# Transformer block on 8 cores: the last head pair, the residual, the second layer norm, the FFN and the output in two halves of 256 tokens, with gated weights and token-major products

**Profile.** One profiled execution on the slowest core, in us unless ns is written; L12 is line 12 of the kernel. 1 busy time (PEld: TensorE's weight loads), 2 busy tenths in 40 slices (PEclk: granted clock), 3 DMA queues, 4 the chain that ended last, 5 costly groups with the idle time before them and its releaser, 6 DMA issues.

```text
span 140.9 us, 3538 instructions; the slowest of 8 cores (138.2 to 141.0 us)
## 1 busy us (share of the span) xinstructions
PE 130.1 (92%) x1328; PEld 72.3 (51%) x1331; DVE 110.1 (78%) x233; ACT 79.9 (57%) x213; POOL 84.5 (60%) x105
## 2 busy tenths in 40 slices
PE   6999999989999984999999999999889999999970
PEld 2433344644664653556557566465466983344420
DVE  0877959999999992999999999964777768895430
ACT  4236568846775780777778668545737213664520
POOL 1326056975698696389779949849886995000000
PEclk9999999999999999999999999999999999999996
DMA  4895699938949879924672953850000000000002
GB/s 103 207 202 179 145 193 218 194 86 193 163 126 194 264 165 191 297 26 99 133 109 56 180 113 72 159 112 1 0 5 0 5 0 0 0 0 0 5 0 77
DMA packets 10946, 15.04 MB, mean 107 GB/s; under 512 B 1392, under 2 KB 7568, under 8 KB 10928
## 3 DMA queue, kind: packets, MB, share of 16 engines
q1 hardware_dynamic: 10640, 14.57, 47.7%
q10 hardware_dynamic: 288, 0.23, 0.8%
HBM read 8.06 MB, written 0.43 MB: 60 GB/s over the span
## 4 chain that ended last, share of the span: by engine, by line
PE 80%; DVE 10%; ACT 3%; issue 3%; POOL 1%; DVEq 0%; POOLq 0%; ACTq 0%
PE twin L1246 10%; PE twin L1257 8%; PE twin L1226 6%; PE twin L1284 5%; PE twin L1119 5%; PE twin L1286 5%; PE twin L1285 5%; PE twin L1335 3%; PE twin L1326 3%; PE twin L1160 2%; PE twin L1508 2%; PE twin L1494 2%; PE twin L1510 2%; PE twin L1497 2%; PE twin L1495 2%
## 5 line engine op out<-in xcount | busy, mean ns | idle before, releaser
L546 POOL TENSOR_TENSOR probs_lo<-probs 128x512 f16<-128x512 f32 x62 | 63.1, 1041 | 16.5 <-DVE probs L950 16.5
L940 DVE TENSOR_REDUCE row_max<-twin 128x2 f32<-128x1024 f32 x28 | 34.2, 1221 | 6.2 <-PE twin L1226 5.5
L662 ACT ACTIVATE probs<-twin 128x294 f32<-128x294 f32 (+1 forms) x64 | 23.1, 360 | 15.4 <-PE twin L1257 12.7
L950 DVE TENSOR_TENSOR probs<-twin,exp_bias 128x218 f32<-128x218 f32 (+1 forms) x64 | 27.9, 444 | 3.6 <-ACT twin L664 3.6
L664 ACT ACTIVATE twin<-twin 128x218 f32<-128x218 f32 (+1 forms) x64 | 26.1, 408 | 0.0
L1286 PE MATMUL twin<-v_hi,probs_lo 128*128 128x65 f16 x240 | 23.4, 193 | 2.2 <-issue 2.2
L1246 PE MATMUL twin<-op_a 128*128 128x512 f16 x64 | 24.5, 382 | 0.7 <-DVE probs L950 0.7
L1284 PEld LDWEIGHTS twin<-v_hi,probs 128*128 128x128 bf16 x240 | 21.9, 97 | 6.2 <-issue 3.8
L1257 PE MATMUL twin<-op_b 73*128 73x512 f16 x64 | 24.4, 381 | 0.0
L1284 PE MATMUL twin<-v_hi,probs 128*128 128x65 f16 x240 | 23.5, 194 | 0.0
L1285 PE MATMUL twin<-v_lo,probs 128*128 128x64 f16 x240 | 23.4, 193 | 0.0
(11 more groups left out here) (162 smaller groups left out, 230.2 us busy)
## 6 DMA issues: line engine op xcount, KB each, us to landing
op_a<-parts SPq DMA_DIRECT2D x32, 128.0 KB, 2.5
exp_bias<-bias_scratch SPq DMA_DIRECT2D x8, 384.0 KB, 5.6
op_b<-parts SPq DMA_DIRECT2D x16, 128.0 KB, 2.5
w_raw<-in_w SPq DMA_DIRECT2D x7, 256.0 KB, 6.9
w_raw<-in_w SPq DMA_DIRECT2D x2, 768.0 KB, 4.7
x<-in_x SPq DMA_DIRECT2D x1, 256.0 KB, 3.8
w_raw<-in_w SPq DMA_DIRECT2D x2, 128.0 KB, 6.1
wmod<-in_wmod SPq DMA_DIRECT2D x1, 256.0 KB, 8.8
```

Of the source, the lines that this page charges most:

```text
L546: pool.tensor_tensor(probs_lo[:, o:o + S], probs[:, o:o + S], probs[:, o:o + S].bitcast(BF16)[:, 1:2 * S:2], ALU.subtract).then_inc(lo_poo ...
L662: act.activation(probs[:, o + q0:o + q1], st_bank(n, hh, kt)[:, q0:q1], ACT.Exp)
L940: dve.reduce_max(row_max[:, t:t + TPB + 1:TPB], ROUGH[:, :].rearrange("p (h c) -> p h c", c=S), AXX).then_inc(top_done, 2)
L950: dve.tensor_tensor(probs[:, o + q0:o + q1], st_bank(n, hh, kt)[:, q0:q1], exp_bias[:, g2 - c0:g2 - c0 - (q1 - q0):-1], ALU.mult).then_inc ...
```

**Starting point.**

| what | value |
|---|---|
| time, median of 3 runs | 143.69 us (143.28 to 144.01) |
| the profiled execution's own time | 142.8 us |
| span of its slowest core (core 2) | 141.0 us |
| spans of the 8 cores | 138.2 to 141.0 us |
| mean granted TensorE clock of the cores | 0.992 to 1.000 |
| PE busy | 130.3 us (92%) |
| DVE busy | 110.1 us (78%) |
| POOL busy | 84.7 us (60%) |
| ACT busy | 79.9 us (57%) |
| share of PE in the chain that ended last | 79% |

**Computes.**

```python
# per batch element: x is 512 x 128; mod gives shift, scale and gate vectors of 128
ga = (2 * (ga >= 0) - 1) * jnp.maximum(jnp.abs(ga), 0.25)      # gb likewise
h = _layernorm(x) * (1 + ca) + sa
x = x + ga * attention(h)          # 16 heads of 64, scores + relative bias, softmax, @ Wo
h = _layernorm(x) * (1 + cb) + sb
top1 = argmax(h @ gate_w.T)        # 2 routed experts, one chosen for each token
routed = sum_e (relu((h * (top1 == e)) @ w1[e] + b1[e]) @ w2[e] + b2[e])
shared = relu(h @ sw1 + sb1) @ sw2 + sb2                       # hidden size 512
x = x + gb * (routed + shared)
```

**Patch.**

- The last pair (7) is done in two halves of 256 queries. A unit is two key tiles x 256 queries in one bank; 8 units take the place of 8 tiles. Each half of the attention has its own normalisation, turn and output product.
- All eight pairs add their output product into the residual's banks token-major (128 tokens x 128 features per product); the feature-major product, its scaled copy and its four turns are gone. The turned contexts of all pairs are kept.
- The gates are computed by DVE in the head, spread over the partitions by one product, and POOL multiplies Wo and the FFN's second weights by them in place. The second layer norm of half 0 runs between attention products and the FFN's first products of half 0; that of half 1 runs among the FFN's products of half 0. The two stretches of idle matmuls beside the second layer norm are gone.
- The FFN is 24 chunks of 128 hidden units x 256 tokens. Its second product is token-major into the residual's bank: six products of 128 columns per chunk instead of three of 512 columns per old chunk. The scaled copy and the four turns at the end are gone; the kept residual, with the gated bias, is added at once.
- The FFN weights come in six transfers of 256 KB. POOL splits four of the six blocks between the probabilities of pairs 2 to 6, one ahead of the last pair, one behind it.
- In the pairs before the last, some operations change places in the order of their engine.

```diff
-        ctxT = sb("ctxT", [P, S])
-        ctx_kept = sb("ctx_kept", [P, (PAIRS - 2) * S])
-        attn_T = sb("attn_T", [P, S])
+        ctxT = sb("ctxT", [P, PAIRS * S])
...
-        CTX_BANKS = (bank[2], bank[0])
-        RESID_BANKS = (bank[4], bank[5])
-        GATE_BANK, MOE_BANK = WOUT, PV
-        UP_BANKS = (bank[0], bank[1], bank[2])
-        MOE_BACK = (TURN, bank[2])
-        LN_BANKS = ((bank[0], bank[1]), (TURN, bank[2]))
+        RESID_BANKS = (PROJ, bank[4])
+        LAST_PV = (PV, bank[5])
+        UP_BANKS = (bank[2], bank[0], bank[1])
+        GATE_BANKS = (PV, bank[5])
+        LN_BANKS = ((bank[0], bank[1]), (bank[1], TURN))
...
-                if it == 1:
-                    sp.dma_start(w_raw[:, W1:W2], ins["w"][:, W1:W2]).then_inc(ffn_in[0], 16)
-                if it == 2:
-                    sp.dma_start(w_raw[:, W2:WCOLS], ins["w"][:, W2:WCOLS]).then_inc(ffn_in[1], 16)
+                if 1 <= it < 1 + FFN_BLOCKS:
+                    load_ffn(it - 1)
...
+            def ffn_gated(k):
+                o = W1 + FFN_ORDER[k] * PAIR_COLS
+                block = w_raw[:, o:o + PAIR_COLS].rearrange("p (a c) -> p a c", c=P)
+                pool.wait_ge(ffn_in[k], 16)
+                pool.wait_ge(rows_done, 1)
+                pool.tensor_tensor(block, block, gate_row(1, PAIR_COLS // P), ALU.mult).then_inc(w2_gated, 1)
...
+            def out_weights_gated(n):
+                for i in (n, n + 1):
+                    pool.wait_ge(*pair_loaded(i, WO))
+                pool.wait_ge(rows_done, 1)
+                weights = w_raw[:, n * PAIR_COLS:(n + 2) * PAIR_COLS].rearrange("p (n c) -> p n c", n=2)[:, :, WO:WO + P]
+                pool.tensor_tensor(weights, weights, gate_row(0, 2), ALU.mult).then_inc(wo_gated, 1)
...
+                if 2 <= it < 6:
+                    out_weights_gated(2 * it - 4)
                 if it + 3 < PAIRS:
                     pair_weights_lo(it + 3)
+                lo(it, 0, 0)
                 lo(it, 0, 1)
                 lo(it, 0, 2)
+                if it == 4:
+                    gate_difference()
                 lo(it, 0, 3)
                 lo(it, 1, 0)
+                if it in (3, 5):
+                    ffn_gated(it - 2)
                 lo(it, 1, 1)
+                if it in (2, 4, 6):
+                    ffn_weights_lo(max(it - 3, 0))
                 lo(it, 1, 2)
-                if it == 4:
-                    gate_difference()
                 lo(it, 1, 3)
+                if it in (4, 6):
+                    ffn_weights_lo(it - 2)
+            gate_weights_lo()
             lo(LAST - 1, 0, 0)
+            ffn_weights_lo(max(3, 0))
             lo(LAST - 1, 0, 1)
             lo(LAST - 1, 0, 2)
             lo(LAST - 1, 0, 3)
@@ -602,19 +646,18 @@
             lo(LAST - 1, 1, 1)
             lo(LAST - 1, 1, 2)
             lo(LAST - 1, 1, 3)
-            ffn_weights_lo(0)
-            lo(LAST, 0, 0)
-            lo(LAST, 0, 1)
-            lo(LAST, 0, 2)
-            lo(LAST, 0, 3)
-            lo(LAST, 1, 0)
-            lo(LAST, 1, 2)
-            expert_constants()
-            for k in range(1, FFN_BLOCKS - 1):
-                ffn_weights_lo(k)
-            inverse_std(1)
-            for k in range(FFN_BLOCKS - 1, FFN_BLOCKS):
-                ffn_weights_lo(k)
+            ffn_weights_lo(4)
+            ffn_gated(5)
+            lo_unit(0)
+            lo_unit(1)
+            lo_unit(2)
+            lo_unit(3)
+            lo_unit(4)
+            lo_unit(5)
+            lo_unit(6)
+            inverse_std(1, 0)
+            ffn_weights_lo(5)
+            inverse_std(1, 1)
...
+            def gate_diagonals():
                 act.wait_ge(gates_ready, 1)
-                act.activation(gate_diag[:, :], ident, ACT.Copy, scale=gates[:, 0:1]).then_inc(diag_done, 1)
+                for k, scale in enumerate((gates[:, 0:1], gates[:, 1:2], b2g[:, 0:1])):
+                    mm = act.activation(gate_diag[:, k * P:k * P + P], ident, ACT.Copy, scale=scale)
+                mm.then_inc(diag_done, 1)
+            def gate_rows_out():
+                act.wait_ge(spread_gate, 1)
+                act.activation(gate_rows[:, :], TURN[:, 0:3 * P], ACT.Copy).then_inc(rows_done, 1)
...
+            def relu(i):
+                half, c = i // CHUNKS, i % CHUNKS
+                b, o = (2, 0, 1)[c // HC] * HC + c % HC, (i % 8) * S // 2
+                act.wait_ge(up_done, i + 1)
+                if i >= 8:
+                    act.wait_ge(down_done, i - 7)
+                    act.wait_ge(hid_lo_done, i - 7)
+                act.activation(hid[:, o:o + S // 2], UP_BANKS[i % 3][:, 0:S // 2], ACT.Relu,
+                               bias=b1T[:, b:b + 1]).then_inc(hid_done, 1)
...
-            act.wait_ge(down_done, CHUNKS)
-            for half in HALVES:
-                act.activation(moe_T[:, half], MOE_BANK[:, half], ACT.Identity, bias=b2g[:, 0:1],
-                               scale=gates[:, 1:2]).then_inc(moe_done, 1)
...
+            def keep_rows(half):
+                dve.tensor_tensor(x[:, HALVES[half]].rearrange("p (t c) -> p t c", c=P),
+                                  RESID_BANKS[half][:, HALVES[half]].rearrange("p (t c) -> p t c", c=P),
+                                  gate_row(2, 2), ALU.add).then_inc(x_kept, 1)
+            def rows_out(half):
+                dve.wait_ge(down_done, CHUNKS * (half + 1))
+                dve.wait_ge(x_kept, half + 1)
+                dve.tensor_tensor(x[:, HALVES[half]], x[:, HALVES[half]], RESID_BANKS[half][:, HALVES[half]],
+                                  ALU.add).then_inc(y_done, 1)
...
+            gates_from_mod()
...
+            lo_unit(7)
+            row_stats(1, 0)
+            row_mean_var(1, 0)
+            add_eps(1, 0)
+            last_reciprocals(1, 0)
+            last_normalise(1, 0)
+            normalise_rows(1, 0)
+            last_reciprocals(1, 1)
+            last_normalise(1, 1)
+            modulated_rows(1, 0, 3, 4)
+            modulated_lo(1, 0)
+            keep_rows(0)
+            mask(0, 0, 0)
+            mask(0, 0, 1)
+            hidden_lo(0)
+            hidden_lo(1)
+            hidden_lo(2)
+            row_stats(1, 1)
+            row_mean_var(1, 1)
+            mask(0, 1, 0)
+            add_eps(1, 1)
+            hidden_lo(3)
+            mask(0, 1, 1)
+            hidden_lo(4)
+            normalise_rows(1, 1)
+            hidden_lo(5)
+            hidden_lo(6)
...
+            def scores_unit(u):
+                half, hh, kts = u // 4, u // 2 % 2, u % 2
+                pe.wait_ge(band_done, 8 * LAST + u - 2)
+                if u == 0:
+                    pe.wait_ge(*spread_a_done(LAST))
+                    pe.wait_ge(*spread_b_done(LAST))
+                    pe.wait_ge(mrow_in, 32 * LAST + 16)
+                a, b, q = cols_a(LAST, hh), cols_b(LAST, hh), half * S // 2
+                for i, kt in enumerate(unit_tiles(half, kts)):
+                    o = unit_bank(u)[:, i * S // 2:(i + 1) * S // 2]
+                    pe.matmul(o, op_a[:, a + kt * P:a + kt * P + P], op_a[:, a + S + q:a + S + q + S // 2],
+                              start=True, stop=False)
+                    mm = pe.matmul(o, op_b[0:B_ROWS, b + S + kt * P:b + S + kt * P + P],
+                                   op_b[0:B_ROWS, b + q:b + q + S // 2], start=False, stop=True)
+                mm.then_inc(scores_done, 1)
...
+            def token_product(n, half):
+                pe.wait_ge(ctx_out, n + 1 + (n == LAST and half == 1))
+                pe.wait_ge(wo_gated, n // 2 + 1)
                 o = n * PAIR_COLS + WO
-                pe.wait_ge(ctx_out, n + 1)
-                if n == 0:
-                    pe.wait_ge(*projection_read(LAST, 2))
-                pe.matmul(WOUT[:, :], w_raw[:, o:o + P], ctx_of(n), start=n == 0, stop=n == LAST - 2).then_inc(wo_done, 1)
-            def token_product(n, half):
-                for t in range(half * TPB // 2, (half + 1) * TPB // 2):
-                    cols = slice(t * P, t * P + P)
-                    mm = pe.matmul(RESID_BANKS[half][:, cols], ctxT[:, cols],
-                                   wo_gated[:, (n - LAST + 1) * P:(n - LAST + 2) * P],
-                                   start=False, stop=n == LAST and t % (TPB // 2) == 1)
-                return mm
+                for t in (2 * half, 2 * half + 1):
+                    mm = pe.matmul(RESID_BANKS[half][:, t * P:t * P + P], ctxT[:, n * S + t * P:n * S + t * P + P],
+                                   w_raw[:, o:o + P], start=False, stop=n == LAST and t % 2 == 1)
+                if n == LAST:
+                    mm.then_inc(resid, 1)
...
+            def down(i):
+                half, c = i // CHUNKS, i % CHUNKS
+                w = ((2, 0, 1)[c // HC] * HC + c % HC) * D
+                pe.wait_ge(ffn_lo_done, 2 * (c // HC) + 2)
+                pe.wait_ge(hid_lo_done, i + 1)
+                if c == 0:
+                    pe.wait_ge(x_kept, half + 1)
```

(233 more changed lines are left out.)

637 lines of the change are left out of this document (301 added, 336 removed).

**After the run.** The edit saved 4.7% of the run time.

| | before | after |
|---|---|---|
| time, median of 4 runs | 143.49 us (142.62 to 144.01) | 136.61 us (136.58 to 137.82) |
| ratio, 95% interval | | 0.9528 (0.9471 to 0.9585) |
| span of the slowest core in the profile | 141.0 us | 134.7 us |
| spans of the 8 cores | 138.2 to 141.0 us | 134.0 to 134.7 us |

The account below looks back on a forecast made before the run. PE was taken to bound the kernel. Terms of -2.5 (norm), -1.5 (exit), +0.5 (narrow operations), +0.3 (POOL) and +0.2 (gates) summed to -3.0 us: 140.7 us, range 137.8 to 143.2 us.

Parts of the forecast that it names:

- hiding the second layer norm: From first row statistics to gate product, PE does little for about 4.5 us; 2.5 us credited, half 0's serial chain remaining.
- the exit: After the FFN, 135.82 to 141.0 us: scaled copy and turns before the last addition go; 1.5 us credited.
- narrower operations: FFN low parts and hidden chunks become 24 half-wide ones with twice the fixed cost; DVE can become the limit; 0.5 us charged.
- POOL: Pairs 2 to 6: splits and gating add roughly 9 us to POOL, which has little free time; 0.3 us charged.
- the gates in the head: Gate arithmetic on DVE in the head may cost 0.2 us.
- strongest rival: POOL delays products with V, PE waits 2 us in the loop, FFN waits 3 us for DVE: 145.0 us; slower 0.09.

**Why the prediction had the direction and missed the size.**

The prediction said 140.7 us: 2.5 us gained by hiding the second layer norm, 1.5 us at the exit, 1.0 us charged for narrower operations, POOL and the gates in the head. The measured time is 136.6 us, 6.9 us below the kernel before. The main cause of the gain is the tail from pair 6 on: on the slowest cores its stretches are shorter by 1.24 us (pair 6), 2.75 us (pair 7 to the last FFN product) and 2.31 us (exit), together 6.3 us. Inside that the largest single piece is that the norm of half 1 runs among FFN products: with this norm put ahead of the FFN again and nothing else changed, the kernel took 141.03 us, and on a core with the full clock PE stood for 3.6 us instead of 0.6 from pair 6 to the last FFN product. The rest of the span comes out even: pair 2 lost a stop, and pairs 1 to 5 took 2.45 us less, while pair 0 took 2.27 us more.

The forecast gain of 3.0 us and the 6.3 us between the two spans differ as follows. Short were the norm (0.4 us), PE work that is gone (1.1 us, no term), the exit (0.8 us) and two charges that never fell due (0.8 us). Two larger errors nearly cancel: the loads of the FFN weights (2.4 us gained, no term) and the gates in the head (2.1 us more than charged). That those two cancel is luck. The first 20 us, 0.2 us longer after, make up the rest.

1. **The stretch up to the last FFN product, given one term of 2.5 us: it fell by 4.0 us.** This is the step that failed in the tail. The term was for the norm: I took 4.5 us of the kernel before, in which PE does little that counts, and kept 2.0 us for half 0's serial chain. In that part PE in fact stood or ran idle matmuls for 2.7 us and worked for the rest. The size of the term was near all the same, partly by luck: from pair 6's first scores to the last FFN product PE's empty time went from 3.5 us to 0.6 us, 2.9 us, of which about 2.4 us beside the norm and 0.5 us in the last pair. What the prediction left out is the other 1.1 us, work of PE that the change takes away. About half of it is the output products: six feature-major ones, eight token-major ones and the turns took about 8.0 us, the 32 token-major ones that replace them 7.4 us. Pair 6, in which PE stands in neither kernel, is shorter because ten token-major products stand there in place of four feature-major ones. The other half is not split further. The run with half 1's norm put back shows what the overlap is worth: PE waited 2.3 us for the normalised rows, and then 1.0 us more in the first FFN stretch, where chunks without other work between them wait for ACT.
2. **The exit, credited with 1.5 us: right, with one term left out.** The last addition started 1.58 us behind the end of the last FFN product before and starts 0.02 us behind it after: 1.56 us, as forecast. But what follows the end of the last addition also shrank, from 141.00 - 137.79 = 3.21 us to 134.70 - 132.24 = 2.46 us; the first half's output is now added 5.1 us ahead of the second's and its store is under way early, where before both stores left back to back. Together 2.31 us. That the early store is the reason was not tested by itself.
3. **Twenty-four narrow operations, charged 0.5 us: the estimate was right and cost nothing.** The low part took 418 ns (I had 400). But PE waits 0.28 us for the first half's rows at the start of the FFN and then for nothing: its FFN and gate products took 16.7 us before and 16.8 us after. DVE had the time: before it had stood 3.6 us in the FFN for ACT's chunks.
4. **POOL, charged 0.3 us, and as strongest rival 2 us: cost nothing in the pair loop.** POOL was busy 20.00 us of 20, as the rival said, and yet pairs 1 to 5 together took 53.38 us, as long as the 53.41 us of the old kernel's core that had no stop there. POOL filled its idle time, and the products with V that need its results still came in time to keep PE's pace; PE waits for POOL once, for 0.25 us, in the last pair.
5. **The gates in the head, charged 0.2 us: far too low.** Nine small operations with waits for the pipe between them kept DVE from 19.19 to 22.16 us, ahead of a row maximum that PE needs. Pair 0 took 14.59 us instead of 12.32. That arithmetic alone, moved into the head of the kernel before, lengthened pair 0 from between 12.3 and 12.7 us to between 13.4 and 15.7. How the 2.27 us split between it and the other changes of order in pair 0 stays open.
6. **The six transfers, given no term: a gain I did not see.** On six of eight cores of the kernel before PE stopped for 1.08 to 2.25 us in pair 2, with no releaser in the profile. I read the page of the slowest core but not where its "issue" time lay. Six transfers alone in the old kernel brought pair 2 from between 12.1 and 13.2 us on those cores down to between 10.8 and 11.5 us, but its time only to a ratio of 0.9956 (0.9903 to 1.0009). The two large transfers put back into the new kernel gave 138.87 us (spans 134.1 to 137.2 us) instead of 136.9 (133.9 to 134.9), but by another wait: PE stood for up to 2.0 us for row maxima that landed up to 5.3 us after they were asked for, instead of 1.6 to 2.5 us. So it is shown that the large transfers bring stops in either kernel; in the old one their price is 0 to 1.4 us of the time, in the new one 1.3 to 2 us, from runs on two chips. How they bring the stop without a releaser is inferred from the order of packets and is not tested by itself.

**What to carry to other kernels.**

Where a serial chain stands between two PE-bound stages, half of the tokens can run the chain while the other half keeps PE busy; count for it also the waits of the next stage's first chunks (1.0 us here), which then have something to run between. When a change replaces products, add up PE's work on both sides as a term of its own. Add up spans between fixed marks (here the first scores of each pair) on several cores, as two errors of over 2 us cancelled in this sum; look at each "issue" piece above half a microsecond, and compare the cores that lack it. A stop that comes back in an experiment may be another one: read its releaser on PE itself before calling it the same. Small constants belong where the engine has slack, not ahead of the first reduction that another engine waits for.

**What the runs showed of the hardware.**

The stop of PE without a releaser goes with a late packet of the instruction queue. The DMA views of core 0 (which stops at 52.37 us for 2.25 us) and of core 7 (which has no such stop) each show one such packet; on core 0 it is in the microsecond from 52, on core 7 in the one from 43, beside the same kind of load:

```profile
core 0 of [0, 1, 2, 3, 4, 5, 6, 7], span 140.9 us
...
q1 hardware_dynamic: 122, 0.21, 85.4%
q8 instruction: 1, 0.02, 5.8%
```

```profile
core 7 of [0, 1, 2, 3, 4, 5, 6, 7], span 138.9 us
...
q1 hardware_dynamic: 209, 0.20, 88.6%
q8 instruction: 1, 0.02, 7.0%
```

Between 44 and 52 us core 0 moved no packet of that queue; core 5, which has no stop either, moved one in the microsecond from 49. On the six cores that stop the packet began between 51.2 and 52.6 us, and PE went on 1.35 to 1.54 us after the packet's end on each of them: on core 3 the packet ended at 52.11 us and PE went on at 53.49, on core 2 at 53.50 and 54.86. The short stops that six transfers leave (0.26 to 0.53 us) end 1.33 to 1.44 us behind such a packet too. This suggests that PE ran out of instructions whose block stood behind the loads; it was not tested by itself. The Trainium skill, in Runtime: NRT & Kernel Launch, section Instruction fetch mechanics, says that each engine's instructions are refilled in blocks of 16 KiB while it runs and that crossing a block is mostly hidden. The packets here (0.18 MB in 11) fit the size; that they are hidden holds for the new kernel, and for the old one with 256 KB transfers but for stops of up to 0.53 us, and not, on six of eight cores, for the old one with 768 KB transfers.

A small transfer lands late behind large ones: with two transfers of 768 KB in the new kernel the 1 KB row maxima of pair 3 took 2.61 to 5.30 us from issue to landing, with six of 256 KB 1.6 to 2.5 us, and PE's stop of 0.51 to 1.98 us on seven cores ends with that landing.

Neither stop comes with the large transfers at every place: with a later head (the gates moved alone) seven of eight cores of the old kernel had no stop in pair 2, and in the new kernel the stop without a releaser did not come at all. And since the time is that of the slowest of eight cores, a stop that strikes some cores for 1 to 2 us in some runs widens the scatter: 136.6 to 137.5 us in six runs without large transfers, 141.6 to 143.5 us in the reference runs of the kernel before that the ratio uses.
